# The attention of an audio tower written out straight for four clips a turn

**Trace summary.** How to read it: one execution, slowest core, us unless ns; L and a number is a source line. 1 busy time by engine, 2 the same in 40 slices (tenths; PEclk the granted TensorE clock), 3 DMA queues, 4 the chain that set the end, 5 groups by cost and what they waited for, 6 DMA issues and landing times.

```text
span 1343.3 us, 22273 instructions
## 1 busy us (share of the span) xinstructions
PE 1286.3 (96%) x6668; PEld 1051.3 (78%) x6668; DVE 1140.4 (85%) x1501; ACT 957.5 (71%) x1517; POOL 317.8 (24%) x347
## 2 busy tenths in 40 slices
PE   5999888879999999999999999999999999999998
PEld 5997555546888888888888888888888888888886
DVE  3332789976999999999999999999999999999997
ACT  2333455547788787887878878788787787878876
POOL 2111244421222222222222222222222222222220
PEclk8999999969999999999999999999999999999999
DMA  5440000022223333333233333333333333333321
GB/s 170 121 118 18 2 1 0 0 80 95 106 105 105 105 119 123 122 111 105 105 105 105 105 109 119 121 124 108 105 105 105 105 105 109 122 119 123 107 98 45
DMA packets 44840, 129.54 MB, mean 96 GB/s; under 512 B 4818, under 2 KB 32786, under 8 KB 36754
## 3 DMA queue, kind: packets, MB, share of 16 engines
q1 hardware_dynamic: 44818, 129.26, 28.8%
HBM read 126.98 MB, written 2.26 MB: 96 GB/s over the span
## 4 chain that ended last, share of the span: by engine, by line
PE 86%; DVE 8%; issue 2%; ACT 1%; SPq 1%; POOL 1%; DVEq 0%; DMA 0%; ACTq 0%; POOLq 0%
PE ps L636 13%; PE ps L626 13%; PE ps L627 12%; PE ps L625 12%; PE ps L638 12%; PE ps L637 12%; DVE cbuf L918 2%; PE ps L435 2%; PE ps L425 2%; PE ps L436 1%; PE ps L437 1%; DVE rflat L985 1%; DVE gbuf L933 1%; DVE gbuf L925 1%; PE ps L445 1%
## 5 line engine op out<-in xcount | busy, mean ns | idle before, releaser
L804 ACT ACTIVATE gbuf<-ps,b_col 128x512 f32<-128x512 f32 (+1 forms) x768 | 511.3, 666 | 200.7 <-PE ps L627 200.6
L1034 DVE TENSOR_TENSOR gbuf<-gbuf,cbuf 128x1024 f32<-128x1024 f32 (+1 forms) x384 | 511.8, 1333 | 71.1 <-ACT gbuf L804 60.8
L1041 DVE TENSOR_TENSOR parts_lo<-gbuf,parts_hi 128x1024 fp32r<-128x1024 f32 (+1 forms) x384 | 475.0, 1237 | 6.4 <-ACT parts_hi L813 6.4
L813 ACT ACTIVATE parts_hi<-gbuf 128x1024 fp32r<-128x1024 f32 (+1 forms) x384 | 390.1, 1016 | 4.0 <-DVE gbuf L1034 4.0
L636 PE MATMUL ps<-parts_lo,w_hi 128*128 128x512 f32 (+1 forms) x768 | 299.5, 390 | 0.7 <-DVE parts_lo L1041 0.7
L626 PE MATMUL ps<-x_hi,w_lo 128*128 128x512 f32 (+1 forms) x768 | 294.7, 384 | 0.0
L627 PE MATMUL ps<-x_hi,w_hi 128*128 128x512 f32 (+1 forms) x768 | 294.3, 383 | 0.0
L625 PE MATMUL ps<-x_lo,w_hi 128*128 128x512 f32 (+1 forms) x768 | 293.6, 382 | 0.4 <-ACT gbuf L804 0.2
L638 PE MATMUL ps<-parts_hi,w_hi 128*128 128x512 f32 (+1 forms) x768 | 293.4, 382 | 0.0
L637 PE MATMUL ps<-parts_hi,w_lo 128*128 128x512 f32 (+1 forms) x768 | 292.9, 381 | 0.0
L348 POOL TENSOR_TENSOR pool_tick<-eps_cols 128x1 f32<-128x1 f32 x62 | 12.2, 196 | 771.4 <-PE ps L638 771.4
(11 more groups left out here) (119 smaller groups left out, 963.5 us busy)
## 6 DMA issues: line engine op xcount, KB each, us to landing
cbuf<-comb_scratch SPq DMA_DIRECT2D x62, 1472.0 KB, 6.3
w_raw<-in_L_ffn_w SPq DMA_DIRECT2D x128, 128.0 KB, 5.8
gbuf<-in_x SPq DMA_DIRECT2D x32, 256.0 KB
gbuf<-in_x SPq DMA_DIRECT2D x32, 112.0 KB
cbuf<-comb_scratch SPq DMA_DIRECT2D x4, 512.0 KB, 4.5
out_y<-cbuf SPq DMA_DIRECT2D x5, 256.0 KB, 2.5
W_raw<-in_L_tok_W SPq DMA_DIRECT2D x1, 1024.0 KB, 4.8
cbuf<-comb_scratch SPq DMA_DIRECT2D x2, 448.0 KB, 4.1
```

Of the source, the lines that this page charges most:

```text
L804: act.activation(gbuf[:, gs, s:s + m], ps[:, 6 + t % 2, 0:m], ACT.Gelu, bias=b1_col[:, b, :]).then_inc(gelu_done, 1)
L813: act.activation(g_hi[:, gs, s:s + n], gbuf[:, gs, s:s + n], ACT.Copy).then_inc(hi_done, 1)
L1034: dve.tensor_tensor(gbuf[:, gs, s:s + n], gbuf[:, gs, s:s + n], cbuf[:, cs, s:s + n], ALU.mult).then_inc(mul_done, 1)
L1041: dve.tensor_tensor(g_lo[:, gs, s:s + n], gbuf[:, gs, s:s + n], g_hi[:, gs, s:s + n].bitcast(F32), ALU.subtract).then_inc(lo_done, 1)
```

**Timings so far.**

| | us |
|---|---|
| time, median of 3 (1350.67 to 1354.4) | 1350.74 |
| span of the profiled execution | 1343.3 |
| TensorE (PE) busy | 1286.3 |
| VectorE (DVE) busy | 1140.4 |
| ScalarE (ACT) busy | 957.5 |
| GpSimd (POOL) busy | 317.8 |

**Task.**

```python
tokens = einsum('bnpd,edp->bne', patches, Wr) + b          # 46 tokens a clip
h = tokens
q, k, v = split(layernorm(h) @ w_qkv)                      # 8 heads of 16
attn = softmax(einsum('bhqd,bhkd->bhqk', q, k) * 16**-0.5)
h = h + einsum('bhqk,bhkd->bhqd', attn, v).reshape @ w_out + b_out
x = layernorm(h)
probs = softmax(x @ router_w + router_b)                   # 64 experts
comb = softmax of the 42 largest probs, 0 elsewhere
y = einsum('teh,ehd->ted', gelu(x @ w1 + b1), w2) + b2
out = h + einsum('ted,te->td', y, comb)
```

**Change tried.** The attention takes four clips a turn, 16 turns and 7 more for the pipeline to empty, and all 23 are written out without a loop. Projections of queries and keys run on 184 columns at once. ScalarE copies the keys to SBUF, and GpSimd makes the masked copies, four to a clip: a mask of a quarter of the partitions serves rows 0 to 63 for heads 0 to 3 and rows 64 to 127 for heads 4 to 7. The scores are eight matmuls over 64 rows each and 184 columns, in place of two over 128 rows and 368 columns for each pair. Maximum, subtraction, exponential, sum and the scaling by the sum work on 736 columns at once. The lags are shorter: scores, exponents and sums of quad t-1, transposes of t-2, weighing, output projection and residual of t-3. The last group no longer has buffers of its own except a PSUM bank. Tokens lie in their natural order, clip by clip, from the embedding's output on.

```diff
...
+        k_st = carve(2 * QN).rearrange("p (s a n) -> p s a n", s=2, a=4)
+        v_blk = carve(3 * 4 * D).rearrange("p (s a d) -> p s a d", s=3, a=4)
+        prob = carve(2 * 16 * N).rearrange("p (s r j h n) -> p s r j h n", s=2, r=2, j=2, h=4)
+        o_st = carve(2 * QN).rearrange("p (s n) -> p s n", s=2)
+        smax = carve(2 * 16).rearrange("p (s h) -> p s h", s=2)
+        ssum = carve(2 * 16).rearrange("p (s h) -> p s h", s=2)
...
+        pT = gflat[:, 0:2 * 8 * P].rearrange("p (s j c n) -> p s j c n", s=2, j=2, c=4)
...
+        k_blk = gflat[:, TOK + 4 * GN:2 * TOK].rearrange("p (s a h n) -> p s a h n", s=2, a=4, h=4)
+
+        S_PS = ps[:, 0:2, 0:2 * QN].rearrange("p r (j n) -> p r j n", j=8)
+        PT_PS = [ps[0:PN, 2 + j, :].rearrange("p (c n) -> p c n", c=4) for j in range(2)]
+        Q_PS = ps[:, 4, 0:QN]
+        K_PS = ps[:, 4, QN:2 * QN]
+        V_PS = ps[0:PN, 5, :]
+        O_PS = ps[:, 6, 0:QN]
+        PR_PS = ps[:, 6, QN:2 * QN]
+        NORM_BANK = [7] * (GROUPS - 1) + [1]
...
-        COMBINED = {PAIRS + 1: (0,), PAIRS + 2: (1, 2)}
-        COMB_BANK = (0, 2, 3, 4, 5, 0, 2, 3)
+        TURNS = 2 * GROUPS + 7
+
+        def started(t, lag):
+
+            return 0 <= t - lag < QUADS
+
+        def group_at(t, lag):
+
+            g = (t - lag) // 2
+            return g if (t - lag) % 2 == 0 and 0 <= g < GROUPS else None
+
+        COMBINED = {QUADS: (0, 1), QUADS + 1: (2, 3), QUADS + 2: (4,), QUADS + 4: (5,)}
+        COMB_BANK = (4, 5, 4, 5, 4, 5, 4, 5)
...
+            def mask(i):
+
+                if i == 0:
+                    pool.wait_ge(s_const, 15)
+                pool.wait_ge(at_s["k"], i + 1)
+                pool.tensor_tensor(k_blk[:, i % 2, :, :, :],
+                                   k_st[:, i % 2, :, :].rearrange("p a (u n) -> p a u n", u=1).to_broadcast([P, 4, 4, N]),
+                                   quarter_mask[:, :].rearrange("p (a h n) -> p a h n", a=1, n=1).to_broadcast([P, 4, 4, N]),
+                                   ALU.mult).then_inc(at_s["kb"], 1)
+
+            def weights_of(i):
+
+                s = i % 2
+                pool.wait_ge(at_s["rec"], i + 1)
+                probs = prob[:, s, :, :, :, :].rearrange("p r j h n -> p (r j h) n")
+                pool.tensor_tensor(probs, probs,
+                                   ssum[:, s, :].rearrange("p (h a) -> p h a", a=1).to_broadcast([P, 16, N]),
+                                   ALU.mult).then_inc(at_s["p"], 1)
+
+            def low_part(g):
+
+                pool.wait_ge(r_s["xh"], g + 1)
+                cols = slice(g * GN, (g + 1) * GN)
+                pool.tensor_tensor(x_lo[:, cols], xg, x_hi[:, cols].bitcast(F32), ALU.subtract).then_inc(r_s["xl"], 1)
+
+            def stage(i):
+
+                if i % 2 == 0:
+                    pool.wait_ge(ln["xn"], i // 2 + 1)
+                if i >= 2:
+                    pool.wait_ge(at_s["qk"], i - 1)
+                src = xn[:, i * QN:(i + 1) * QN].rearrange("p (a u n) -> p a u n", a=4, u=1)
+                pool.tensor_copy(x_st[:, i % 2, :, :, :], src.to_broadcast([P, 4, 2, N])).then_inc(at_s["xst"], 1)
+
+            stage(0)
+            stage(1)
             invert(GROUPS - 1, 0, diag)
-            pool.wait_ge(ln["xn"], GROUPS)
...
+            for t in range(TURNS):
+                if 2 <= t + 1 < QUADS:
+                    stage(t + 1)
+                g = group_at(t, 7)
+                if g is not None:
+                    low_part(g)
+                if started(t, 0):
+                    mask(t)
+                if started(t, 1):
+                    weights_of(t - 1)
+                g = group_at(t, 5)
+                if g is not None:
+                    invert(GROUPS + g, 0, diag2)
 
             with pool.Fori(0, EX2) as i:
...
+            def project_in(i):
+
+                if i % 2 == 0:
+                    pe.wait_ge(ln["xn"], i // 2 + 1)
+                if i:
+                    pe.wait_ge(at_s["q"], i)
+                tok = xn[:, i * QN:(i + 1) * QN]
+                pe.matmul(Q_PS, wqkv_sb[:, 0:D], tok, start=True, stop=True)
+                pe.matmul(K_PS, wqkv_sb[:, D:2 * D], tok, start=True, stop=True)
+                pe.wait_ge(at_s["xst"], i + 1)
+                for a in range(4):
+                    mm = pe.matmul(V_PS[:, a * D:(a + 1) * D], x_st[:, i % 2, a, :, :], wqkv_sb[:, 2 * D:3 * D],
+                                   start=True, stop=True)
                 mm.then_inc(at_s["qk"], 1)
 
...
+            def scores(i):
+
+                s = i % 2
+                pe.wait_ge(at_s["q"], i + 1)
+                pe.wait_ge(at_s["kb"], i + 1)
+                if i:
+                    pe.wait_ge(at_s["sub"], i)
+                for j in range(2):
+                    for r in range(2):
+                        for b in range(2):
+                            rows = slice(64 * r, 64 * r + 64)
+                            a = 2 * j + b
+                            mm = pe.matmul(ps[64 * b:64 * b + 64, r, j * QN:(j + 1) * QN], q_st[rows, s, a, :],
+                                           k_blk[rows, s, a, :, :], start=True, stop=True)
                 mm.then_inc(at_s["s"], 1)
...
+            def flip(i):
...
+            def weigh(i):
+
                 pe.wait_ge(at_s["pt"], i + 1)
-                if not first:
-                    pe.wait_ge(at_s["ost"], i)
-                for c in range(4):
+                if i:
+                    pe.wait_ge(at_s["res"], i)
+                for j in range(2):
                     for b in range(2):
-                        rows = slice(32 * c, 32 * c + 32)
-                        mm = pe.matmul(ps[rows, 5, b * N:(b + 1) * N], v_blk[0:PN, vs, b, rows],
-                                       pT[0:PN, s, c, 64 * b:64 * b + N], start=True, stop=True)
+                        for c in range(4):
+                            rows = slice(32 * c, 32 * c + 32)
+                            a = 2 * j + b
+                            mm = pe.matmul(O_PS[rows, a * N:(a + 1) * N], v_blk[0:PN, i % 3, a, rows],
...
+            def project_out(i):
+
                 pe.wait_ge(at_s["ost"], i + 1)
...
+            centre(GROUPS - 1, GROUPS - 1)
+            pe.transpose(ps[:, 6, 0:P], b1_raw[:, :], ident[:, :]).then_inc(s_b1t, 1)
+            for t in range(TURNS):
+                if started(t, 3):
+                    weigh(t - 3)
+                if started(t, 1):
+                    scores(t - 1)
+                if started(t, 0):
+                    project_in(t)
+                if t == 0:
+                    variance(GROUPS - 1, sq)
+                if t == 1:
+                    spread(GROUPS - 1, diag)
+                g = group_at(t, 5)
+                if g is not None:
+                    pe.wait_ge(at_s["res"], 2 * (g + 1))
+                    if g:
+                        pe.wait_ge(r_s["sub"], g)
+                    centre(g, GROUPS + g, NORM_BANK[g])
+                g = group_at(t, 6)
+                if g is not None:
+                    spread(GROUPS + g, diag2, NORM_BANK[g])
+                if started(t, 2):
+                    if t == 2:
+                        pe.wait_ge(s_b1, 1)
+                    flip(t - 2)
+                if started(t, 3):
+                    project_out(t - 3)
+                if t == QUADS:
+                    pe.wait_ge(at_s["q"], QUADS)
                 for g in COMBINED.get(t, ()):
                     combine(g, COMB_BANK[g])
-
...
+            def heads(i):
+
+                act.wait_ge(at_s["qk"], i + 1)
+                act.activation(k_st[:, i % 2, :, :], K_PS.rearrange("p (a n) -> p a n", a=4), ACT.Copy).then_inc(at_s["k"], 1)
+                act.activation(q_st[:, i % 2, :, 0:N], Q_PS.rearrange("p (a n) -> p a n", a=4), ACT.Copy, scale=SCALE)
+                src = V_PS.rearrange("p (c u d) -> p c u d", u=2, d=HD)
+                dst = v_blk[0:PN, i % 3, :, :].rearrange("p a (c u d) -> p (a c) u d", u=2, d=HD)
+                for u in range(2):
+                    op = act.activation(dst[:, :, u, :], src[:, :, u, :], ACT.Copy, scale=parity_mask[0:PN, u, 0:1])
+                op.then_inc(at_s["q"], 1)
+
+            def exponents(i):
+
+                act.wait_ge(at_s["sub"], i + 1)
+                flat = prob[:, i % 2, :, :, :, :].rearrange("p r j h n -> p (r j h n)")
+                act.activation(flat, flat, ACT.Exp).then_inc(at_s["exp"], 1)
+
+            def mixed(i):
+
+                act.wait_ge(at_s["o"], i + 1)
+                act.activation(o_st[:, i % 2, :], O_PS, ACT.Copy).then_inc(at_s["ost"], 1)
+
+            def flipped(i):
+
+                act.wait_ge(at_s["t"], i + 1)
+                for j in range(2):
+                    op = act.activation(pT[0:PN, i % 2, j, :, :], PT_PS[j], ACT.Copy)
+                op.then_inc(at_s["pt"], 1)
...
+            for t in range(TURNS):
+                if started(t, 3):
+                    mixed(t - 3)
```

(249 more changed lines are left out.)

86 lines of the change are left out of this document (18 added, 68 removed).

**Forecast.** VectorE was taken to bound the old attention loop, a loop through TensorE and ScalarE the new one. Five passes save 2 us, the tail 9, filling is even: 1340 us, range 1322 to 1360, chance of faster 0.54.

**Effect.** Change in run time: -0.51%.

The kernel after took 1340.01 us (median of 11 executions, 1335.93 to 1347.2) and the kernel before, beside it on the same chip, 1349.43 us. The ratio is 0.9949 with a 95% interval of 0.9933 to 0.9964, that is 6.9 us less (4.9 to 9.0). The two medians lie 9.4 us apart; what follows goes by the ratio. The profiled execution of after has a span of 1336.3 us, that of before 1343.3.

A forecast was written before the change was run, and what follows sets the result against it.

The forecast's parts named there:

- VectorE bounds the loop before, and gets down to about 14 us a group: Attention loop: VectorE busy nearly all of 18.9 us a group; masks off it save 4.2, wider operations 1.5.
- The relief is not reached, because a loop through TensorE and ScalarE closes in each turn: Attention turn: the next weighing waits for ScalarE's copies and exponents; about 8 us, plus 1.3 to 2.2 for norm and router.
- A group takes 18.5 us: Attention loop: two turns a group take 18.5 us after overlap, against 18.9 before; five passes save 2 us.
- about 3 for the rest: TensorE's share of twice a pair's work in a turn, besides 1.3 us for the values; estimated.
- The way to a slower end: Attention turns: eight small score matmuls and the loop through ScalarE cost 1.2 us more each, 19 over 16 turns, giving 1359.
- ScalarE's four terms: ScalarE's work in a turn: transposes 1.2 us, values 0.9, exponents 0.8, queries and keys 0.6.
- The end of the stage gives 9 us, 20 instead of 29: From the attention loop's end to the first expert matmuls: 20 us instead of 29, saving 9.
- No third set of buffers: Attention's tail: counted with fewer pipeline steps as a reason for 20 us instead of 29.
- Filling the pipeline is even: Start of the attention stage: filling the pipeline neither gains nor loses time.

**Why the prediction was right, and where its parts were not.**

**The main cause.** The time fell by 6.9 us because VectorE no longer bounds every turn of the attention. Between 140 and 260 us its busy time fell from 105.0 to 75.8 us, and a group of eight clips takes 17.3 us instead of 18.8. That it is the load was tried: an idle VectorE operation of the masks' size, added to the kernel after, brought a group back to 18.0 us and the kernel to 1346.74 (ratio to before 0.9986, with 0.9949 for the kernel after). With the masks themselves put back on VectorE a group took 18.0 us too. So of the 1.5 us a group, about 0.7 come from taking the masks' load off VectorE, and 0.8 from the rest of the new layout. What in the layout gives these 0.8 (wider operations, half as many masked copies, shorter lags, no loop) was not tried part by part.

In the time of the whole kernel neither part gains anything by itself: with the new layout and the masks put back the median was 1348.35 us (1.0004), and with the masks moved to GpSimd in the old layout 1362.43 (1.0112). The likely link is the price of the masks. Splitting the rows in two halves of 64 needs four masked copies of a clip's keys instead of eight, so GpSimd does four clips in 1.42 us, where the old layout needs 3.1 us on GpSimd and 2.1 on VectorE; that half the copies would also pay at two clips a turn was not tried. The medians carry some of TensorE's clock besides: with the masks put back, two of ten executions took 1339.2 and 1340.4 us, at a mean clock of 0.976, and the other eight 1345 to 1351, at 0.963 to 0.970. What lowers the clock stays open.

**VectorE bounds the loop before, and gets down to about 14 us a group.** Right in kind, and the fall was well sized: forecast were 5.7 us a group, and the busy shares give 105.0/120 x 18.8 = 16.4 us before and 75.8/120 x 17.3 = 10.9 after, so 5.5. The level was set too high: VectorE was said to be busy in nearly all of the 18.9 us, and its own terms, 18.9 less 4.2 and 1.5, make 13.2 and not 14.

**The relief is not reached, because a loop through TensorE and ScalarE closes in each turn.** Right for every other turn. There the chain of waits after runs weighing, scores, projections, then ScalarE's copies, exponents and copies of the transposes, then the next weighing (9.3 us). In the turn between it leaves ScalarE after the exponents and goes through VectorE's sum and norm and the router's logits (8.1 us). One more ScalarE copy a turn, 0.48 us each, lengthened the kernel by 6.3 us, and it stands in the chain once in two turns.

**A group takes 18.5 us.** Too long: 17.3. The parts of both engines in the loop were mis-sized. TensorE's was put at 1.3 us for the values and about 3 for the rest. At full clock it measured 3.0 us (from 206.01 to 209.04), with 0.89 for the values and 2.1 for the rest. Weighing took half a microsecond, and the eight small score matmuls 0.8 us for four clips; before, the scores of one pair took 6.7 us / 8 = 0.84. The way to a slower end that the prediction named, that these matmuls and the loop through ScalarE cost 1.2 us more a turn than counted, did not come. Where the projections ran at half clock, as in about every other turn, TensorE's part took 4.6 us: the estimate stood between the two without knowing of them. ScalarE's four terms were put at 3.5 us together (the 0.6 for queries and keys stands in none of the lines named for it) and took 2.9 in the chain (0.32 + 0.22 + 0.71 + 0.70 + 0.97), since one copy starts before the last has ended: two of 0.59 us took 0.97. So the five groups gave 7.6 us, not 2.

**The end of the stage gives 9 us, 20 instead of 29.** Wrong: in the two traces it gave 2.2 us, counted from the second norm of group 5 (33.1 us instead of 35.3). Even that is not firm: in the run with an idle VectorE operation, whose end is the same as that of the kernel after, this stretch took 37.0 us, at a lower granted clock. "No third set of buffers" was counted as a gain, and the trace shows it as a loss. Before, the centring of the last group started at 285.25 us, 0.06 after the last residual had ended. After, it waits until the router's first part of the group before, the maximum of the logits and its subtraction, is done; the program has this wait for every group, also for the last, whose norm has a PSUM bank of its own (start, duration, operation, idle time before it and what ended it):

```profile
275.04 0.40 DVE L935 SCALAR_TENSOR_TENSOR hT<-ps,bias_cols,hT 128x184 f32<-128x184 f32 x1
...
278.48 0.36 DVE L975 TENSOR_TENSOR rflat<-ps,rflat 128x192 f32<-128x192 f32 x1
...
278.98 0.90 PE L447 MATMUL ps<-hT,centring 128*128 128x368 f32 x2 [2.40 <-DVE rflat L975]
```

That is 3.5 us after the last residual. From the last residual's end to the last combination before the experts it takes 21.3 us (275.44 to 296.79), against 19.8 before (285.19 to 305.03). That the wait costs this was read from the trace and not tried.

**Filling the pipeline is even.** Nearly, in these two traces: it costs 1.6 us. This term moves with the clock. The kernel after was granted 0.83 between 140 and 160 us; two of its variants that were granted 0.94 and 1.00 there, with the masks put back and with the output projection issued five times, reached the second norm of group 0 at 172.97 and 172.03 us, before the 175.68 of the kernel before.

**The sum.** 1340 us against 1340.01 owes something to chance. The forecast was 11 us less than before; the terms came out at 7.6 + 2.2 - 1.6 = 8.2 us in the traces and 6.9 us in the ratio, and the kernel before measured 1349.43 us here instead of 1350.74. The direction and its reason held; the split did not: the loop gave more than forecast and the end less.

**What to carry to other kernels.**

Moving work from the busiest engine to an idle one paid here only where the work had also got small enough for the slower engine and held up nothing in its order that was ready sooner. Against having the masks on VectorE, the same move gave +83 us ahead of work that was ready, +15 us behind it and, with half the copies and four clips a turn, -7 us. The Trainium skill, page "GPSIMD Engine Reference", section 4.1, puts two-input elementwise work on GpSimd at about twice VectorE's time; here the masks' multiply over 736 columns took 1.42 us on GpSimd and, put back on VectorE, 0.91, so about 1.6 times and not twice. And when a pipeline's lags are shortened, write down the ring of waits that one turn then closes and add up its engines: here one such sum, and not the busiest engine's load, set every other turn.

**What the runs showed of the hardware.**

The same kernel's executions differ with the clock that TensorE was granted in them: the kernel after took 1336.59 us at a mean clock of 0.975 and 1346.89 at 0.963, and its other executions, 1335.93 to 1347.2 us, lie within 3 us of a straight line through time and clock. In this stage TensorE switches between its two levels, 1.2 and 2.4 GHz: the same eight value projections took 0.89 us in one turn and 1.72 in another. The Trainium skill, page "TensorE: Matmul & The Clock Gate", Part 1, says that a monitor sets the clock by how busy the array has been. The kernel after, busy for 91.26 us of 120 and granted 0.88, and the kernel before, 100.00 and 1.00, agree in direction; the run with repeated projections, 107.77 us and 0.91, does not fit, so busy time as the profile counts it doesn't settle it.

The scores in 64-row halves took about the same time for four clips (0.78 to 0.85 us at full clock) as the full-height ones had for two (0.84 us), which fits matmuls on different quarters of the array running side by side. No run tried this by itself.
